# Layer 3 of an eight-layer network: 48x96 gathered places in place of all 48 experts over all 1,024 tokens

### Which function is being tuned?

```python
logits = x @ gate_weight.T                       # 1024 x 128, the experts not kept at -inf
probs = softmax(where(old_to_new == -1, -inf, logits))
top_v, top_i = top_k(probs, 8)
top_v = top_v / sum(top_v)
flat_e, flat_w = old_to_new[top_i].reshape(-1), top_v.reshape(-1)
oh = flat_e[:, None] == arange(48)
pos = sum(cumsum(oh, axis=0) * oh, axis=-1) - 1   # running count within an expert
valid = pos < 96
xb = zeros((48, 97, 256)).at[flat_e, where(valid, pos, 96)].set(x[tok])[:, :96]
g, u = split(einsum("ech,eoh->eco", xb, gate_up_proj), 2)   # 96 hidden values each
out = einsum("eci,ehi->ech", silu(g) * u, down_proj)
final = zeros_like(x).at[tok].add(out[flat_e, min(pos, 95)] * (flat_w * valid)[:, None])
```

### Which lines change?

Layer 3 no longer goes through the blocks. From the running counts VectorE makes, for each group of four experts (384 places, three chunks of 128), 0/1 matrices of tokens by places. TensorE multiplies the tokens' high and low fp16 parts by them, which gathers 384 transposed tokens; gate, up and down are computed for the 96 places of each expert; and TensorE adds the results, multiplied by the token's weight on eviction, to the tokens with the same matrices, which a DMA has transposed. Twelve groups are pipelined: the next group's gathering stands between gate/up and down, and the group before is added after down. The experts' weights are split by ScalarE and VectorE (the first four by GpSimd, ahead of the layer). GpSimd's first staging of layer 4 now waits for the last addition.

```diff
-FFN = {0: (0, 8), 1: (8, 40), 3: (48, 36), 5: (84, 16), 7: (100, 12)}
-FFN_ORDER = [0, 1, 3, 5, 7]
-BLOCKS = 112
-
-SELECTED = [1, 3]
+FFN = {0: (0, 8), 1: (8, 40), 5: (48, 16), 7: (64, 12)}
+BLOCKS = 76
+SELECTED = [1]
...
+INTER3 = 96
+QUAD = 4
+QUADS = KEPT // QUAD
+CHUNKS = QUAD * CAP // P
+QS = QUAD * CAP
+EW = 2 * 2 * INTER3 + D
+DOWN_PIECES = (((0, 0, 96), (1, 96, 128)), ((1, 0, 64), (2, 64, 128)), ((2, 0, 32), (3, 32, 64), (3, 64, 128)))
+YS = 16.0
...
+            def expert_load(e):
+                j = e % QUAD
+                if e >= 2 * QUAD:
+                    sp.wait_ge(we_lo, e - 2 * QUAD + 1)
+                elif e >= QUAD:
+                    sp.wait_ge(we_first, j + 1)
+                else:
+                    sp.wait_ge(w_split, FFN[1][0] + FFN[1][1])
+                sp.dma_start(w_in[:, j, 0:EW], w_experts[e]).then_inc(we_land[j], 16)
+            def turn_chunks(q):
+                for c in range(CHUNKS):
+                    sp.wait_ge(s3_hot, q * CHUNKS + c + 1)
+                    if q > 1:
+                        sp.wait_ge(s3_c, q - 1)
+                    sp.dma_start(hot_t[q % 2][:, c, :].rearrange("p (k t) -> p k t", k=NT),
+                                 hot[q % 2][:, c, :, :].rearrange("p t s -> p (t s)"),
+                                 transpose=True).then_inc(s3_hot_t[q % 2], 16)
+            first5 = FFN[5][0] // RING
+            weight_blocks(1, first5)
...
+            def experts3():
+                for e in range(QUAD):
+                    hi, lo = expert_weights(e)
+                    w = w_in[:, e, 0:EW]
+                    pool.wait_ge(we_land[e], 16)
+                    if e == 0:
+                        pool.wait_ge(blk_done, 2 * (FFN[1][0] + FFN[1][1]))
+                    nc.gpsimd.tensor_tensor(hi, w, ws_col[:, 0:1].broadcast_to([P, EW]), ALU.mult).then_inc(s_we, 1)
+                    nc.gpsimd.tensor_scalar(w, w, WS, None, ALU.mult).then_inc(s_we, 1)
+                    pool.wait_ge(s_we, 2 * e + 2)
+                    nc.gpsimd.tensor_tensor(lo, w, hi, ALU.subtract).then_inc(we_first, 1)
...
+                adapter_values()
+                pool.wait_ge(s3_c, QUADS)
...
+            def experts3():
+                turn_experts()
+                map_experts()
+                pe.wait_ge(s3_key, 1)
+                for b in range(4, 8):
+                    nc.tensor.matmul(bank[b][:, :], zeros16[:, 0:P], zeros16[:, :], start=True, stop=True,
+                                     skip_group_check=True)
+                pe.wait_ge(s3_x, 1)
+                pe.wait_ge(s3_w, 1)
+                def gather(q):
+                    v = hot[q % 2]
+                    if q:
+                        pe.wait_ge(s3_ws, q)
+                    for k in range(KT):
+                        if q:
+                            pe.wait_ge(s3_gl, 2 * (q - 1) + k + 1)
+                        if k == 0:
+                            pe.wait_ge(s3_hot, CHUNKS * (q + 1))
+                        for i in range(NT):
+                            for a in range(2):
+                                m = nc.tensor.matmul(bank[2 + k][:, 0:QS], x16[a][:, i, k * P:(k + 1) * P], v[:, :, i, :],
+                                                     start=(i + a == 0), stop=(i + a == NT), skip_group_check=True)
+                        if k == 0:
+                            for c in range(CHUNKS):
+                                e = QUAD * q + c
+                                for i in range(NT):
+                                    w = wsplit[:, i, :].rearrange("p (a e) -> p a e", a=2)[:, :, e:e + 2]
+                                    m = nc.tensor.matmul(bank[2][:, QS + 4 * c:QS + 4 * c + 4], v[:, c, i, :], w,
+                                                         start=False, stop=(i == NT - 1), skip_group_check=True)
+                        m.then_inc(s3_g, 1)
+                def gate_up(q):
+                    pe.wait_ge(s3_gl, 2 * q + 2)
+                    if q:
+                        pe.wait_ge(s3_yl, CHUNKS * q)
+                        pe.wait_ge(we_lo, QUAD * q)
+                    else:
+                        pe.wait_ge(we_first, QUAD)
+                    for a in range(2):
+                        for j in range(QUAD):
+                            hi, lo = expert_weights(QUAD * q + j)
+                            sl = slice(j * CAP, (j + 1) * CAP)
+                            pairs = []
+                            for k in range(KT):
+                                c = slice((2 * k + a) * INTER3, (2 * k + a + 1) * INTER3)
+                                pairs.append((hi[:, c], lo[:, c], xe[q % 2][:, 0, k, sl], xe[q % 2][:, 1, k, sl]))
+                            m = mm3(bank[a][0:INTER3, sl], pairs)
+                    m.then_inc(s3_u, 1)
+                def down(q):
+                    pe.wait_ge(s3_hl, q + 1)
+                    for c in (0, 2, 1):
+                        for j, s0, s1 in DOWN_PIECES[c]:
+                            hi, lo = expert_weights(QUAD * q + j)
+                            sl = slice(c * P + s0, c * P + s1)
+                            pair = (hid_hi[0:INTER3, q % 2, sl], hid_lo[0:INTER3, q % 2, sl],
+                                    hi[0:INTER3, EW - D:EW], lo[0:INTER3, EW - D:EW])
+                            m = mm3(bank[c % 2][s0:s1, (c // 2) * D:(c // 2 + 1) * D], [pair])
+                        m.then_inc(s3_y, 1)
+                def add_tile(q, c, i):
+                    for a in range(2):
+                        m = nc.tensor.matmul(bank[4 + i // 2][:, (i % 2) * D:(i % 2 + 1) * D],
+                                             hot_t[q % 2][:, c, i * P:(i + 1) * P], y16[q % 2][:, a, c, :],
+                                             start=False, stop=False, skip_group_check=True)
+                    return m
+                def chunk_ready(q, c):
+                    pe.wait_ge(s3_yl, CHUNKS * q + c + 1)
+                    pe.wait_ge(s3_hot_t[q % 2], 16 * CHUNKS * (q // 2 + 1))
+                def combine(q):
+                    for c in range(CHUNKS):
+                        chunk_ready(q, c)
+                        for i in range(NT):
+                            m = add_tile(q, c, i)
+                    m.then_inc(s3_c, 1)
...
+                gather(0)
+                for q in range(QUADS):
+                    gate_up(q)
+                    if q + 1 < QUADS:
+                        gather(q + 1)
+                    down(q)
+                    if q:
+                        combine(q - 1)
+                combine_last(QUADS - 1)
...
+            def tokens3():
+                act.wait_ge(ln_xn, 4 * NT)
+                nc.scalar.activation(x16[0], xn[:, :, :], ACT.Copy, scale=XS).then_inc(s3_xh, 1)
+            def experts3():
+                def gather_high(q):
+                    for k in range(KT):
+                        act.wait_ge(s3_g, 2 * q + k + 1)
+                        if q > 1:
+                            act.wait_ge(s3_u, q - 1)
+                        nc.scalar.activation(xe[q % 2][:, 0, k, :], bank[2 + k][:, 0:QS], ACT.Copy).then_inc(s3_gh, 1)
+                def weights_high(q):
+                    for e in range(QUAD * q, QUAD * (q + 1)):
+                        act.wait_ge(we_land[e % QUAD], 16 * (q + 1))
+                        if q > 1:
+                            act.wait_ge(s3_y, CHUNKS * (q - 1))
+                        nc.scalar.activation(expert_weights(e)[0], w_in[:, e % QUAD, 0:EW], ACT.Copy, scale=WS
+                                             ).then_inc(we_hi, 1)
+                gather_high(0)
+                for q in range(QUADS):
+                    act.wait_ge(s3_u, q + 1)
+                    if q > 1:
+                        act.wait_ge(s3_hid, q - 1)
+                    nc.scalar.activation(silu3[q % 2], bank[0][0:INTER3, 0:QS], ACT.Silu, scale=XW).then_inc(s3_silu, 1)
+                    act.wait_ge(s3_hid, q + 1)
+                    if q > 1:
+                        act.wait_ge(s3_y, CHUNKS * (q - 1))
+                    nc.scalar.activation(hid_hi[0:INTER3, q % 2, 0:QS], hid3[q % 2], ACT.Copy).then_inc(s3_hh, 1)
+                    if q + 1 < QUADS:
+                        weights_high(q + 1)
+                        gather_high(q + 1)
+                    for c in range(CHUNKS):
+                        act.wait_ge(s3_y, CHUNKS * q + (2, 3, 3)[c])
+                        act.wait_ge(s3_ws, q + 1)
+                        if c == 2:
+                            act.wait_ge(s3_yl, CHUNKS * q + 1)
+                        if q > 1:
+                            act.wait_ge(s3_c, q - 1)
+                        nc.scalar.activation(y16[q % 2][:, 0, c, :], bank[c % 2][:, (c // 2) * D:(c // 2 + 1) * D], ACT.Copy,
+                                             scale=w_slot[:, q % 2, c:c + 1]).then_inc(s3_yh, 1)
...
+                nc.vector.tensor_scalar(g3[:, :], g_tanh[:, 3:4], 1.0 / YS, None, ALU.mult)
```

(197 more changed lines are left out.)

11 lines of the change are left out of this document (1 added, 10 removed).

### What does the profiler show before the change?

How to read it: one execution, slowest core, us unless ns; L and a number is a source line. 1 busy time by engine, 2 the same in 40 slices (tenths; PEclk the granted TensorE clock), 3 DMA queues, 4 the chain that set the end, 5 groups by cost and what they waited for, 6 DMA issues and landing times.

```text
span 1671.4 us, 31221 instructions
## 1 busy us (share of the span) xinstructions
PE 1435.9 (86%) x11436; PEld 845.4 (51%) x11436; DVE 1305.4 (78%) x2348; ACT 770.4 (46%) x1470; POOL 902.6 (54%) x788
## 2 busy tenths in 40 slices
PE   4678999999759999679999998578888888995698
PEld 2444555555423332445555554445555565563355
DVE  7858777777679999657777777778889866667885
ACT  4332222222249888332222222389899973332332
POOL 5525666666110050006666666198989892875062
PEclk9989999999955555689999999755555558997799
DMA  5111111111029999501111111199989961111010
GB/s 203 59 40 38 47 47 47 47 47 47 19 48 176 175 179 173 127 1 41 53 48 47 47 47 26 43 148 155 153 150 149 153 117 45 48 48 48 1 39 26
DMA packets 325104, 131.77 MB, mean 79 GB/s; under 512 B 308096, under 2 KB 308608, under 8 KB 324096
## 3 DMA queue, kind: packets, MB, share of 16 engines
q1 hardware_dynamic: 323840, 125.54, 37.4%
q10 hardware_dynamic: 1152, 4.74, 0.8%
HBM read 53.69 MB, written 1.05 MB: 33 GB/s over the span
## 4 chain that ended last, share of the span: by engine, by line
PE 56%; DVE 23%; POOL 8%; ACT 5%; DMA 5%; issue 4%; SPq 1%; POOLq 0%; ACTq 0%; DVEq 0%
PE s_all L708 40%; PE bank L708 8%; DVE small L1758 6%; POOL c_hi L627 2%; DVE xn L1442 2%; PE s_all L792 2%; POOL c_lo L627 2%; PE s_all L963 2%; POOL c_hi L625 1%; DVE stats L1431 1%; PE s_all L718 1%; DVE small L1761 1%; DMA xt_lo<-c_lo 1%; DVE ffbuf L1603 1%; DVE x L1619 1%
## 5 line engine op out<-in xcount | busy, mean ns | idle before, releaser
L504 POOL TENSOR_TENSOR w_hi<-w_in,ws_col 128x768 f16<-128x768 f32 (+1 forms) x112 | 161.9, 1445 | 500.0 <-PE bank L708 490.7
L1574 DVE TENSOR_TENSOR hid_lo<-ffbuf,hid_hi 128x512 f16<-128x512 f32 x152 | 277.3, 1824 | 107.1 <-ACT hid_hi L1196 107.1
L1196 ACT ACTIVATE hid_hi<-ffbuf 128x512 f16<-128x512 f32 x152 | 95.7, 630 | 464.5 <-DVE ffbuf L1572 464.5
L708 PE MATMUL s_all<-xt_hi,w_hi 128*128 128x512 f16 x864 | 259.3, 382 | 19.5 <-DVE ffbuf L1572 8.0
L505 POOL TENSOR_SCALAR w_in<-w_in 128x768 f32<-128x768 f32 (+1 forms) x112 | 274.1, 2448 | 0.0
L708 PE MATMUL s_all<-xt_lo,w_hi 128*128 128x512 f16 x864 | 258.9, 381 | 0.0
L708 PE MATMUL s_all<-xt_hi,w_lo 128*128 128x512 f16 x864 | 258.9, 381 | 0.0
L508 POOL TENSOR_TENSOR w_lo<-w_in,w_hi 128x768 f16<-128x768 f32 (+1 forms) x112 | 184.8, 1650 | 9.4
L1758 DVE TENSOR_REDUCE small<-s_all 128x1 f32<-128x1024 f32 x128 | 155.6, 1215 | 13.0 <-PE s_all L963 13.0
L1287 ACT ACTIVATE ag<-s_all,small 128x1024 int16<-128x1024 f32 x128 | 154.0, 1204 | 19.6 <-DVE small L1761 9.6
L963 PE MATMUL s_all<-ag 32*128 32x512 f16 x256 | 131.4, 616 | 7.9 <-ACT ag L1287 3.5
(11 more groups left out here) (324 smaller groups left out, 2889.3 us busy)
## 6 DMA issues: line engine op xcount, KB each, us to landing
w_in<-in_w_blocks SPq DMA_DIRECT2D x112, 384.0 KB, 3.0
region<-in_w_attn SPq DMA_DIRECT2D x4, 512.0 KB, 10.0
sel<-in_k_sel ACTq DMA_DIRECT2D x1, 1280.0 KB, 5.8
sel<-in_k_sel ACTq DMA_DIRECT2D x1, 1152.0 KB, 5.2
ag<-ag SPq DMA_TRANSPOSE x66, 3.3
x<-in_x_in SPq DMA_DIRECT2D x1, 1024.0 KB, 5.0
region<-in_ctxt SPq DMA_DIRECT2D x1, 1024.0 KB, 9.3
ffbuf<-in_mask ACTq DMA_DIRECT2D x1, 1024.0 KB, 4.8
```

What stands on the lines that cost most here:

```text
L504: nc.gpsimd.tensor_tensor(hi, w, ws_col[:, 0:1].broadcast_to([P, used]), ALU.mult).then_inc(s_g, 1)
L708: m = nc.tensor.matmul(outp, lhs, rhs, start=(first and n == 0), stop=(last and n == len(steps) - 1), skip_group_check=True)
L1196: nc.scalar.activation(hid_hi[:, h, :], hid[:, h, :], ACT.Copy).then_inc(s_hh, 1)
L1574: nc.vector.tensor_tensor(hid_lo[:, h, :], hid[:, h, :], hid_hi[:, h, :], ALU.subtract).then_inc(s_hl, 1)
```

### How long did it take before?

| | us |
|---|---|
| time, median of 3 (lowest to highest) | 1668.23 (1667.75 to 1671.69) |
| time of the profiled execution | 1673.22 |
| its span | 1671.4 |
| TensorE busy | 1435.9 (86%) |
| VectorE busy | 1305.4 (78%) |
| ScalarE busy | 770.4 (46%) |
| GpSimd busy | 902.6 (54%) |

### What was expected?

TensorE was taken to bound layer 3: twelve groups at about 16 us (192 us) plus 14 us exposed at the ends make 206 us instead of 290, 84 less, so 1584 us, range 1562 to 1632.

### Did it help?

Change in run time: -6.4%.

| | before | after |
|---|---|---|
| time, median (lowest to highest), us | 1668.96 (1667.75 to 1671.69, 4 runs) | 1563.40 (1557.99 to 1566.22, 4 runs) |
| ratio to before, 95% interval | | 0.9361 (0.9332 to 0.9391) |
| profiled execution: its time, its span, us | 1673.22, 1671.4 | 1562.07, 1560.3 |
| matmul clock granted, mean | 0.805 | 0.791 |

What follows compares the result with a forecast made beforehand.

Steps and rivals of the forecast that it cites:

- TensorE sets the pace, at 0.415 ns a column: Layer 3, 760 to 1020 us: TensorE busy without a gap at granted clock 1.00; 34,560 columns a group instead of 58,368.
- About 16 us a group: TensorE's time per group of four experts in the new layer 3: 14.3 us of columns plus 0.7 and 0.6; 192 us for twelve.
- The 96-column products: Gate and up of a group, 48 matmuls of 96 columns: cost as much as 128-column ones, 0.6 us more a group.
- The 24 weight matmuls of four columns: Short TensorE matmuls in each group, priced at 31 ns apiece: add 0.7 us a group.
- 14 us exposed at the ends: Start and end of the new layer 3: five items not hidden, 3.8, 2, 3, 3 and 2 us, together 14 us.
- the first 0/1 matrices: Start of layer 3: making the first 0/1 matrices is exposed, 3.8 us.
- the wait for the split of the first gathered tokens: Start of layer 3: the first split of gathered tokens is exposed, 2 us.
- the last group's wait for its hidden values: End of layer 3: the last hidden values are exposed, 3 us.
- The clock's climb: Ends of layer 3: the climb of the clock is exposed, 3 us.
- GpSimd's staging of layer 4's keys: End of layer 3: key staging, which now waits for the layer's end, is exposed, 2 us.
- VectorE (about 11 us a group) and ScalarE hide below TensorE: Each group of layer 3: VectorE about 11 us and ScalarE about 6, below TensorE's about 16.
- The danger named, half clock through many short matmuls: Layer 3: short matmuls and handovers leave TensorE at half clock, groups 31 us, time about 1755 us; chance of slower 0.08.

### Why was the forecast right in kind and 21 us short?

The main cause: in layer 3 TensorE is busy without a gap at a granted clock of 1.00 before (760 to 1020 us) and after (780 to 900 us), and the change cut what it has to do for four experts from 24.2 us (three blocks of hidden columns, each in two halves of 4.03 us) to 14.86 us, although it added gathering and adding back. Twelve groups at 178 us stand in place of 290 us. With half of the gathering matmuls left out of the new kernel (16 of 32 in a group, 2.6 us of columns), the group went from 14.86 to 12.43 us and the kernel from 1563.4 to 1538.1; there VectorE's round began to show in the chain as well. With the old kernel's GpSimd splitting of that layer cut out, VectorE's busy time fell by two fifths and the time didn't move (ratio 1.0000, 0.9983 to 1.0017). So TensorE's columns are the cause, and relief of VectorE is not.

- **TensorE sets the pace, at 0.415 ns a column: right.** The forecast counted 34,560 columns for a group of four experts in place of 58,368; that is 14.3 us by this rate, and 14.86 was measured.
- **"About 16 us a group": 1.14 us too much, 13.7 us over twelve groups.** The parts in the forecast were 15.7 and were rounded up (0.3). The 96-column products were priced as 128-column ones, 2.5 us for 48; they took 2.16, 45 ns each. The 21 down products took 1.55 us where their columns make 2.23, because the pieces of 32 and 64 outputs ran side by side. The 24 weight matmuls of four columns took 0.58 us instead of 0.7. Gathering (5.22 against 5.10) and adding back (5.35 against 5.10) were a little longer than their columns.
- **"14 us exposed at the ends": the larger flaw in reasoning, 12 us.** The items were real and near their forecast sizes: the first 0/1 matrices ran from 733.14 to 736.8 us (3.7 us, forecast 3.8), the wait for the split of the first gathered tokens was 1.2 us (2), and the last group's wait for its hidden values 2.3 us (3). The clock's climb (3) cost 3.6 us: the granted clock stood at 0.50 from 720 to 740 us, and the first gathering took 7.8 us instead of 5.8; then TensorE waited 1.9 us ahead of the second group, which the forecast did not have, and that group's gate and up took 3.83 us instead of 2.16 at a mean granted clock of 0.56. But the old layer had such ends too, and the forecast charged them to the new one alone. From normalisation to the first product 44.2 us passed before and 44.3 after: the old kernel made and turned its weight tables and ran its first gate and up there. The rest, 302.0 us before and 191.9 after, exceeds the dense part by 12 us (302.0 less 290) and by 13.6 (191.9 less 178.3). The net cost is about 2 us.
- **GpSimd's staging of layer 4's keys, which now waits for the layer's end, 2 us: nothing.** GpSimd finished its first stage at 928.9 us, before layer 4's normalisation was done, and next waited for VectorE until 951.6.
- **VectorE (about 11 us a group) and ScalarE hide below TensorE: right, with about 3 us to spare.** VectorE waited 2.4 us a group for TensorE's gate and up. When the low parts of gathering and adding back were both left out, 5.2 us of TensorE's work a group, the group stopped at 11.67 us and VectorE's weight splits and 0/1 matrices led the chain. The new layout is three microseconds a group away from a new limit.
- **The danger named, half clock through many short matmuls: did not come.** From 780 to 900 us the granted clock was 1.00; it was lower only while the layer filled. Its price, about 1755 us, is also added up wrong: twelve groups of 31 us and 14 us at the ends in place of 290 us make 1764.

Together, 13.7 and 12 us make the layer's new time about 26 us too long: 110 us were won in the layer of the profiled executions where 84 were forecast. The medians moved by 105.6 us; the profiled execution of before was itself about 4 us over its median. Both errors had the same sign, so neither hid the other, and the time fell just inside the range, 1.4 us above its lower end.

The down products' overlap is seen in TensorE's timeline of the kernel after (start, duration, instruction, count):

```profile
782.66 0.27 PE L814 MATMUL s_all<-w_hi,hid_hi 96*96 96x256 f16 x1
782.77 0.27 PE L814 MATMUL s_all<-w_lo,hid_hi 96*96 96x256 f16 x1
782.88 0.27 PE L814 MATMUL s_all<-w_hi,hid_lo 96*96 96x256 f16 x1
783.08 0.30 PE L814 MATMUL s_all<-w_hi,hid_hi 96*32 96x256 f16 x3
783.20 0.29 PE L814 MATMUL s_all<-w_lo,hid_hi 96*32 96x256 f16 x3
783.31 0.29 PE L814 MATMUL s_all<-w_hi,hid_lo 96*32 96x256 f16 x3
783.53 0.31 PE L814 MATMUL s_all<-w_hi,hid_hi 96*64 96x256 f16 x2
```

Three matmuls with 32 outputs each start within the 0.11 us that one with 96 outputs takes, and so do two with 64. The Trainium skill, page "TensorEngine Tiling (Array Packing)", section "Key Properties", says that tiles of the array work independently and can load weights and multiply at the same time; these rows agree. Counted by these rows, the seven pieces are four rounds of three matmuls, 12 x 0.11 = 1.3 us; where the width changes, the starts are 0.20 and 0.22 us apart, which adds 0.2, and 1.55 was measured.

### What carries over to other kernels?

Where one engine is full at a steady clock, count its columns in both designs at the rate that the trace shows: gathering and scattering by 0/1 matmuls paid here although they are 24,576 of the new 34,560 columns, because they replaced work of each expert on tokens that it had not taken (at most 96 of 1,024 are). Charge both designs for their ends, from the same anchor to the same anchor, before writing down what the new one exposes. And measure how far the second engine is below the first: here about 3 us a group (14.86 us, and 11.67 us where VectorE's round led the chain) was all that stood between this gain and a VectorE limit.

### What did the runs show of the hardware that was not expected?

- VectorE's passes over two SBUF inputs and GpSimd's passes took turns here, and not at a fixed ratio. The old low-part pass took 1956 ns beside GpSimd's splitting and 693 ns without it, while the pass with one input in PSUM took 678 and 684. With GpSimd loaded in the new kernel, four VectorE passes in a row kept their 3.02 us in most groups, and GpSimd's pass that began 1.05 us after them took 3.47 us, against 1.86 us for the next one; in the first group, where both engines began within 0.03 us, both were longer (4.92 us, and 2.11 instead of 1.47). The Trainium skill, page "SBUF — State Buffer", section "Who interferes with whom", says that a VectorE instruction with two SBUF inputs contends with a GpSimd instruction that reads SBUF, and that issue order decides who blocks. These runs agree with the first (1956 against 693 ns), and with the second only in part: GpSimd's pass that began behind VectorE's lost (3.47 us), but where they began together, both lost.
- A stretch with gaps kept its clock: with the low parts of gathering and adding back left out, TensorE was busy 16.60 of 20 us at a granted clock of 1.00 (2.4 GHz), while attention in the kernel before was busy 16.77 of 20 us at 0.50 (1.2 GHz).
- The 24 weight matmuls of four columns cost 24 ns each (0.58 us), less than the 31 ns of the 48-column ones in the kernel before, both at a granted clock of 1.00.
